# Graph attention and layer norm: the first split of k's weights, two thin matmuls, and the orders of three engines

**Trace summary.** One profiled execution on the slowest core, in us unless ns is written; L12 is line 12 of the kernel. 1 busy time (PEld: TensorE's weight loads), 2 busy tenths in 40 slices (PEclk: granted clock), 3 DMA queues, 4 the chain that ended last, 5 costly groups with the idle time before them and its releaser, 6 DMA issues.

```text
span 119.2 us, 3410 instructions; the slowest of 8 cores (116.8 to 119.2 us)
## 1 busy us (share of the span) xinstructions
PE 110.1 (92%) x1458; PEld 87.1 (73%) x1458; DVE 76.8 (64%) x113; ACT 64.8 (54%) x107; POOL 49.8 (42%) x59
## 2 busy tenths in 40 slices
PE   7996999999999999999899999999999999797920
PEld 5753588888887888888587788878888787675920
DVE  0322849293938979529558998899967594705461
ACT  4205234828720076007859089825675879946961
POOL 1000000000000680399999969448946955030340
PEclk9999999999999999999999999999999999999998
DMA  2899998991000057971103013200115005350125
GB/s 75 176 215 298 294 279 293 271 247 61 0 0 5 5 93 138 371 276 50 47 19 74 0 30 92 67 0 5 47 46 160 19 5 154 91 203 13 75 88 176
DMA packets 9183, 13.60 MB, mean 114 GB/s; under 512 B 1360, under 2 KB 3920, under 8 KB 9168
## 3 DMA queue, kind: packets, MB, share of 16 engines
q1 hardware_dynamic: 8736, 12.99, 38.8%
q10 hardware_dynamic: 432, 0.39, 1.0%
HBM read 9.18 MB, written 2.10 MB: 95 GB/s over the span
## 4 chain that ended last, share of the span: by engine, by line
PE 58%; DMA 13%; POOL 11%; ACT 6%; issue 4%; DVE 3%; SPq 2%; POOLq 0%; DVEq 0%; ACTq 0%
PE ps_r L798 8%; PE ps_r L799 7%; PE ps_r L800 7%; DMA x_raw<-in_xT 7%; DMA resid<-in_x 6%; PE ps_s L880 5%; PE ps_r L920 5%; POOL x_raw L349 5%; PE ps_r L916 4%; PE ps_r L917 4%; PE ps_r L899 4%; PE ps_s L814 3%; PE ps_s L819 2%; PE ps_s L824 2%; ACT w_stage L464 2%
## 5 line engine op out<-in xcount | busy, mean ns | idle before, releaser
L342 POOL TENSOR_TENSOR x_raw<-x_raw,row_max 128x1024 f32<-128x1024 f32 x8 | 15.9, 1998 | 40.1 <-DVE row_max L639 40.1
L464 ACT COPY w_stage<-w_stage 32x512 f32<-32x512 f32 x32 | 19.7, 616 | 12.9 <-DVE w_stage L655 9.0
L349 POOL TENSOR_TENSOR x_raw<-x_raw,row_inv 128x1024 f32<-128x1024 f32 x8 | 15.2, 1904 | 0.0
L655 DVE STREAM_TRANSPOSE w_stage<-x_raw 128x1024 f32<-128x1024 f32 x8 | 9.8, 1228 | 8.0 <-POOL x_raw L349 8.0
L916 PE MATMUL ps_r<-wo_hi,oT_hi 128*128 128x512 f32 (+1 forms) x36 | 13.1, 371 | 0.8 <-ACT oT_hi L471 0.8
L454 ACT ACTIVATE x_raw<-x_raw 128x1024 f32<-128x1024 f32 x8 | 8.4, 1057 | 9.0 <-POOL x_raw L342 8.9
L917 PE MATMUL ps_r<-wo_lo,oT_hi 128*128 128x512 f32 (+1 forms) x36 | 12.9, 366 | 0.0
L798 PE MATMUL ps_r<-wv_hi,x_hi 128*128 128x512 f32 x32 | 12.9, 404 | 0.0
L799 PE MATMUL ps_r<-wv_lo,x_hi 128*128 128x512 f32 x32 | 12.5, 390 | 0.0
L800 PE MATMUL ps_r<-wv_hi,x_lo 128*128 128x512 f32 x32 | 12.5, 390 | 0.0
L358 POOL TENSOR_TENSOR resid<-resid,bo_rows 128x512 f32<-128x512 f32 x8 | 10.2, 1286 | 5.4 <-DMA resid<-in_x 5.4
(11 more groups left out here) (86 smaller groups left out, 225.5 us busy)
## 6 DMA issues: line engine op xcount, KB each, us to landing
resid<-in_x SPq DMA_DIRECT2D x4, 512.0 KB, 9.0
w_stage<-w_stage SPq DMA_DIRECT2D x32, 64.0 KB, 2.0
x_raw<-in_xT SPq DMA_DIRECT2D x7, 256.0 KB, 8.5
out<-resid SPq DMA_DIRECT2D x7, 256.0 KB, 2.0
w_stage<-in_Wk SPq DMA_DIRECT2D x4, 256.0 KB, 8.5
w_stage<-in_Wv SPq DMA_DIRECT2D x4, 256.0 KB, 6.9
x_raw<-in_Wo SPq DMA_DIRECT2D x4, 256.0 KB, 5.6
w_stage<-in_Wq SPq DMA_DIRECT2D x3, 256.0 KB, 8.8
```

The lines of the kernel that those rows point to most:

```text
L342: nc.gpsimd.tensor_tensor(scores[p % SB], scores[p % SB], row_max[:, p % SB, :].unsqueeze(2).to_broadcast([P, HEADS, NODES]), ALU.subtract ...
L349: nc.gpsimd.tensor_tensor(scores[p % SB], scores[p % SB], row_inv[:, p % SB, :].unsqueeze(2).to_broadcast([P, HEADS, NODES]), ALU.mult).th ...
L464: nc.scalar.copy(probsT[p % 2][quadrant(b, h), h], blocksT[p % 2][quadrant(b, h), h]).then_inc(diag_copied, 1)
L655: nc.vector.transpose(blocksT[p % 2], scores[p % SB].rearrange("p j (h k) -> p h j k", h=2)).then_inc(blocksT_ready, 1)
```

**Timings so far.**

| what | value |
|---|---|
| time, median of 3 runs | 121.28 us (121.22 to 126.11) |
| profiled execution: its own time, span | 121.06 us, 119.2 us |
| spans of the 8 cores | 116.8 to 119.2 us |
| PE busy | 110.1 us (92%) |
| VectorE, ScalarE, POOL busy | 76.8, 64.8, 49.8 us |
| DMA | 13.60 MB |

**Computes.**

```python
# x (128, 64, 512), adj (128, 64, 64), weights 512x512, 16 heads of 32
q, k, v = heads(x @ Wq + bq), heads(x @ Wk + bk), heads(x @ Wv + bv)
scores = jnp.einsum('bhqd,bhkd->bhqk', q, k) * 32 ** -0.5
scores = jnp.where(adj[:, None] == 0, -jnp.inf, scores)
attn = jax.nn.softmax(scores, axis=-1)
y = x + jnp.einsum('bhqk,bhkd->bhqd', attn, v).transpose(0, 2, 1, 3).reshape(b, s, 512) @ Wo + bo
out = (y - mean(y)) / sqrt(var(y) + 1e-5)
```

**Modification.** In the first chunk the two thin matmul groups of k are gone and q's three stay. On ScalarE k's first two weight chunks are cast ahead of x's second chunk. The lists of ScalarE, VectorE, POOL and the DMA queue are put in another order; each still holds the same work. The heads of the lists, the last part of POOL's and ScalarE's, and the thin matmuls are shown.

```diff
@@ block.sync
             transpose_across(4)
+            transpose_across(5)
             store(0)
-            transpose_across(5)
             store(1)
@@ block.gpsimd
             shift(1)
+            divide(0)
+            shift(2)
             add_output_bias(0)
-            divide(0)
+            shift(3)
+            divide(1)
+            divide(2)
             add_output_bias(1)
...
             negate_mean(0)
+            divide(4)
+            negate_mean(1)
+            divide(5)
             inverse_deviation(0)
-            negate_mean(1)
-            divide(4)
             inverse_deviation(1)
             shift(6)
-            divide(5)
+            shift(7)
             negate_mean(2)
-            shift(7)
             divide(6)
+            negate_mean(3)
+            divide(7)
             inverse_deviation(2)
-            negate_mean(3)
+            negate_mean(4)
+            negate_mean(5)
             inverse_deviation(3)
-            divide(7)
@@ block.scalar
             split_hi_first_chunk()
-            split_hi(0, 1)
             weight_hi("k", 0)
             weight_hi("k", 1)
+            split_hi(0, 1)
             split_hi(0, 2)
             split_hi(0, 3)
+            split_hi(1, 0)
+            split_hi(1, 1)
             weight_hi("k", 2)
-            split_hi(1, 0)
+            split_hi(1, 2)
+            weight_hi("v", 0)
+            split_hi(1, 3)
             weight_hi("k", 3)
...
             weight_hi("o", 3)
-            k_to_sbuf(4)
             exponential(0)
+            k_to_sbuf(5)
             q_to_sbuf(4)
+            q_to_sbuf(5)
+            q_to_sbuf(6)
             exponential(1)
-            k_to_sbuf(5)
-            q_to_sbuf(5)
-            copy_diagonal(0)
+            exponential(2)
             k_to_sbuf(6)
-            exponential(2)
-            q_to_sbuf(6)
             exponential(3)
             q_to_sbuf(7)
+            copy_diagonal(0)
             k_to_sbuf(7)
...
             exponential(5)
             copy_diagonal(3)
+            attention_hi(2)
             sum_squares(0)
+            attention_hi(3)
             sum_squares(1)
-            attention_hi(2)
-            attention_hi(3)
+            normalise(0)
             copy_diagonal(4)
+            normalise(1)
             exponential(6)
-            normalise(0)
+            exponential(7)
@@ block.vector
             weight_hi("q", 0)
+            weight_lo("q", 0)
             split_lo(0, 0)
-            weight_lo("q", 0)
             weight_lo("k", 0)
+            weight_hi("q", 1)
+            weight_lo("q", 1)
             split_lo(0, 1)
-            weight_hi("q", 1)
             weight_hi("q", 2)
-            weight_lo("q", 1)
+            split_lo(0, 2)
+            weight_lo("q", 2)
             weight_lo("k", 1)
+            split_lo(0, 3)
             weight_lo("k", 2)
@@ block.tensor, project_first
                 def breathe():
-                    if c == 0:
-                        bank = ps_s[:1, CH - 1, :RAMP_COLS] if n == "q" else ps_r[:1, 0, :RAMP_COLS]
-                        nc.tensor.matmul(bank, nc.const_aps.tensor(0.0, [P, 1]), nc.const_aps.tensor(0.0, [P, RAMP_COLS]),
-                                         start=n == "q", stop=n == "q")
+                    if (n, c) == ("q", 0):
+                        nc.tensor.matmul(ps_s[:1, CH - 1, :RAMP_COLS], nc.const_aps.tensor(0.0, [P, 1]),
+                                         nc.const_aps.tensor(0.0, [P, RAMP_COLS]), start=True, stop=True)
...
-                if n == "q":
-                    breathe()
+                breathe()
```

More of the change, by code:

```diff
@@ L382, in _ @@
             shift(1)
+            divide(0)
+            shift(2)
             add_output_bias(0)
-            divide(0)
+            shift(3)
+            divide(1)
+            divide(2)
             add_output_bias(1)
-            shift(2)
             add_output_bias(2)
-            divide(1)
-            shift(3)
-            divide(2)
+            divide(3)
             add_output_bias(3)
@@ L393, in _ @@
             add_output_bias(5)
-            divide(3)
             shift(4)
+            add_output_bias(6)
             shift(5)
-            add_output_bias(6)
             add_output_bias(7)
             negate_mean(0)
+            divide(4)
+            negate_mean(1)
+            divide(5)
             inverse_deviation(0)
-            negate_mean(1)
-            divide(4)
             inverse_deviation(1)
             shift(6)
-            divide(5)
+            shift(7)
             negate_mean(2)
-            shift(7)
             divide(6)
+            negate_mean(3)
+            divide(7)
             inverse_deviation(2)
-            negate_mean(3)
+            negate_mean(4)
+            negate_mean(5)
             inverse_deviation(3)
-            divide(7)
-            negate_mean(4)
             inverse_deviation(4)
-            negate_mean(5)
+            inverse_deviation(5)
             negate_mean(6)
-            inverse_deviation(5)
             inverse_deviation(6)
@@ L506, in _ @@
             split_hi_first_chunk()
-            split_hi(0, 1)
             weight_hi("k", 0)
             weight_hi("k", 1)
+            split_hi(0, 1)
             split_hi(0, 2)
             split_hi(0, 3)
+            split_hi(1, 0)
+            split_hi(1, 1)
             weight_hi("k", 2)
-            split_hi(1, 0)
+            split_hi(1, 2)
+            weight_hi("v", 0)
+            split_hi(1, 3)
             weight_hi("k", 3)
[L515 to L518, removed]
             weight_hi("v", 1)
-            weight_hi("v", 2)
             q_to_sbuf(0)
             weight_hi("o", 0)
+            weight_hi("v", 2)
+            weight_hi("o", 1)
             q_to_sbuf(1)
-            weight_hi("v", 3)
-            weight_hi("o", 1)
             q_to_sbuf(2)
             q_to_sbuf(3)
+            weight_hi("v", 3)
             weight_hi("o", 2)
+            k_to_sbuf(4)
             weight_hi("o", 3)
-            k_to_sbuf(4)
             exponential(0)
+            k_to_sbuf(5)
             q_to_sbuf(4)
+            q_to_sbuf(5)
+            q_to_sbuf(6)
             exponential(1)
-            k_to_sbuf(5)
-            q_to_sbuf(5)
-            copy_diagonal(0)
+            exponential(2)
             k_to_sbuf(6)
-            exponential(2)
-            q_to_sbuf(6)
             exponential(3)
             q_to_sbuf(7)
+            copy_diagonal(0)
             k_to_sbuf(7)
             copy_diagonal(1)
-            copy_diagonal(2)
             attention_hi(0)
             attention_hi(1)
+            copy_diagonal(2)
             exponential(4)
@@ L549, in _ @@
             copy_diagonal(3)
+            attention_hi(2)
             sum_squares(0)
+            attention_hi(3)
             sum_squares(1)
-            attention_hi(2)
-            attention_hi(3)
+            normalise(0)
             copy_diagonal(4)
+            normalise(1)
             exponential(6)
-            normalise(0)
+            exponential(7)
+            copy_diagonal(5)
             sum_squares(2)
-            copy_diagonal(5)
-            exponential(7)
+            attention_hi(4)
             sum_squares(3)
-            normalise(1)
-            attention_hi(4)
             attention_hi(5)
-            normalise(2)
             copy_diagonal(6)
-            normalise(3)
             copy_diagonal(7)
             sum_squares(4)
+            normalise(2)
             attention_hi(6)
             attention_hi(7)
+            normalise(3)
+            sum_squares(5)
             normalise(4)
-            sum_squares(5)
             bring_in_square_root()
@@ L698, in _ @@
             weight_hi("q", 0)
+            weight_lo("q", 0)
             split_lo(0, 0)
-            weight_lo("q", 0)
             weight_lo("k", 0)
+            weight_hi("q", 1)
+            weight_lo("q", 1)
             split_lo(0, 1)
-            weight_hi("q", 1)
             weight_hi("q", 2)
-            weight_lo("q", 1)
+            split_lo(0, 2)
+            weight_lo("q", 2)
             weight_lo("k", 1)
+            split_lo(0, 3)
             weight_lo("k", 2)
+            split_lo(1, 0)
@@ L708, in _ @@
+            split_lo(1, 1)
             weight_hi("q", 3)
-            split_lo(0, 2)
-            split_lo(0, 3)
-            weight_lo("q", 2)
             weight_lo("q", 3)
-            split_lo(1, 0)
+            split_lo(1, 2)
             weight_lo("v", 0)
-            split_lo(1, 1)
+            weight_lo("k", 3)
+            weight_lo("v", 1)
             transpose_biases()
             mark_missing_edges()
-            weight_lo("v", 1)
-            weight_lo("k", 3)
-            split_lo(1, 2)
+            split_lo(1, 3)
@@ L721, in _ @@
             weight_lo("v", 2)
-            weight_lo("o", 0)
             first_k_to_sbuf(0)
-            split_lo(1, 3)
             first_k_to_sbuf(1)
             first_k_to_sbuf(2)
+            weight_lo("o", 0)
```

(38 more changed lines are left out.)

**Forecast.** TensorE was taken to bound the kernel, busy 110.1 of 119.2 us. Head 1.7, middle 0.5 and end 0.7 us made 2.9 us; less 0.9 us for new waits, 2.0 us, so 119.3 us, range 117.8 to 121.3 us.

**After the run.** Run time went down by 2.9%.

The kernel after takes 117.38 us, median of 6 runs; the kernel before took 121.07 us in the runs beside them. The ratio is 0.9707, 95% interval 0.9675 to 0.9738, so 2.9% faster. The forecast was 119.3 us with a range that ended at 117.8 us: the direction was right, the gain of 2.0 us came out 1.8 times as large.

The account below looks back on a forecast made before the run.

Parts of the forecast that it names:

- the head: Start of the kernel: cast order 0.8 us plus thin matmuls 1.4 us, less 0.5 us given back, net 1.7 us.
- The wait for the copy of k in the middle: Middle: TensorE's 0.5 us wait goes, as the divisions no longer stand behind the load of the residual.
- The 0.9 us taken off for new waits in the later lists: Later lists: 0.9 us deducted, as ScalarE's first normalisations stand ahead of copies attention needs, behind two divisions of POOL.
- The end: Near the end: the 0.7 us wait for the attention output's low part goes, with POOL's last division sooner.
- The thin matmuls: k's first chunk, 4.15 us: without thin matmuls three blocks of 0.92 us, 2.76 us, a gain of 1.4 us.
- The cast of k's first weights: At the start TensorE waits 1.2 us for it; cast ahead of x's second chunk, the gain is 0.8 us.
- The 0.5 us given back at the head: Head: k's second low part stands behind x's third chunk, cast from 15.46 us; TensorE may meet it 0.5 us early.

**Why the prediction fell short.**

The main cause of the gain is the order of the later lists of POOL, ScalarE, VectorE and the DMA queue: with them alone the kernel took 118.07 us against 121.04 us, 3.0 of the 3.6 us. About half of that, 1.4 us, is one move in POOL's list, the first division and the third shift ahead of the first output bias: alone it brought 120.81 us to 119.44 us (0.6 to 2.2 us by the interval). Most of the rest is at the end of the kernel: with the later lists alone the time from the fifth pair's attention to the end was 1.2 to 1.5 us shorter on every core, 1.4 us in the mean. That share is read from the traces, and which of the moves there brought it was not run apart.

The prediction divided the gain the other way round. It put the head (k's thin matmuls, and the order of casts and splits at the start) at 1.7 us net and the later lists at 0.3 us net (0.5 for the middle, 0.7 for the end, less 0.9 for new waits). Against the later lists alone the whole kernel after gained only 0.7 us more, 118.07 to 117.38 us, and the later lists gave 3.0 us. The two misses offset each other in part, so that the forecast came as near as 1.9 us by luck.

**The wait for the copy of k in the middle was put at 0.5 us, and it is the term that was most mis-sized: 1.4 us.** The mechanism was right, a division that stood behind the load of the residual. The size was read from TensorE's wait on one core, core 4, and two things were wrong with that. The wait row leaves out part of the loss: on core 4 it says 0.5 us, while the time from first scores to the fifth pair's attention shrank by 0.9 us. The matmuls around it started 0.93 us apart where neighbours start 0.23 us apart, which is 0.7 us lost: the row counts only from the end of the matmul before, and each is shown as 0.39 us long. And core 4 isn't the core that loses most there. The load of the residual let POOL go at 45.8 us on one core and at 49.7 us on another of the same execution. The stretch between the second and third scores was 23.6 us on the luckiest core and 25.2 us on the unluckiest, and the metric takes the slowest core. With that one move in POOL's list it was 23.5 to 23.7 us on all eight. With the new later lists alone the eight spans lay within 0.9 us instead of 2.4 us.

The Trainium skill says in "TensorE: Matmul & The Clock Gate", section "Architectural detail", that ScalarE and VectorE work strictly first in, first out. The trace agrees: a k that TensorE had finished at 51.1 us was copied at 56.90 us, with ScalarE idle for 7.95 us ahead of the four diagonal copies that stood before it in its list.

**The 0.9 us taken off for new waits in the later lists was not there.** The fear was that the first normalisations, ahead of the fifth pair's diagonal copies, would hold attention back. From the third scores to the fifth pair's attention the eight cores took 31.5 to 31.8 us before and 31.5 to 31.7 us after.

**The end was put at 0.7 us and gave 1.4 us.** The wait for the low part of the attention output did go, as said, by the earlier last division; but from the fifth pair's attention to the seventh's core 4 gained 0.96 us, not the 0.7 us of the wait row. A further 0.5 us on core 4, 0.4 us in the mean of the eight cores, lies behind the last attention and wasn't looked for. On core 4 the kernel before had ScalarE in the seventh pair's normalisation (114.94 to 115.75 us) while the last pair's variance was ready at 115.29 us, and its square root came at 115.66 us; in the kernel after the variance was ready at 111.46 us and the root began at 111.49 us. That is 0.3 of the 0.5 us.

**The thin matmuls were put at 1.4 us: about right.** Out alone they brought 121.04 us to 119.64 us, 1.4 us, with an interval from 0.1 to 3.2 us. Out beside the new later lists they brought 118.07 us to 116.95 us, 1.1 us. In the traces k's first chunk went from 4.15 to 2.93 us, 1.2 us: one of its three blocks still stands behind q's last thin pair and takes 1.12 us, where the prediction counted 0.92 us for each.

**The cast of k's first weights was put at 0.8 us: not seen.** With that cast put back behind x's second chunk in the kernel after, the time was 117.25 us, the same within an interval of over 2 us. The wait was real on four cores of the kernel before (0.4 to 1.5 us), but it comes and goes with the landings, and with the new later lists alone a core that waited 1.1 us for it was no slower than the rest, because its q had begun that much sooner.

**The 0.5 us given back at the head was misread.** The prediction took the cast of x at 15.46 us for that of the third chunk, behind which k's second low part now stands. It is the fourth's: the casts of chunks two, three and four began at 10.03, 12.04 and 15.46 us. Something was given back at the head, but elsewhere: the new split order makes q's last low part later, the output weights are asked for at 23.1 instead of 19.6 us (core 5, new order against old), and VectorE's copies of k stand behind their landing. The whole new head with the old later lists took 120.32 us, more than the 119.64 us with the thin matmuls out alone; the kernel after with the old head order took 116.95 us against 117.38 us. Both differences, 0.7 and 0.4 us, lie within their intervals, so that the cost of the new split order is likely and not shown in the times. Its waits are in the traces: 0.3 to 1.8 us on four cores of the one kernel, 0.5 to 2.9 us on three of the other, and none with the old order.

The sum by these runs: 1.1 to 1.4 (thin matmuls) + 1.4 (POOL) + 1.4 (end, from the traces) - 0.4 (output weights, rough) = 3.5 to 3.8 us, against 3.6 us measured.

**What to carry to other kernels.**

On several cores the time is a maximum: look through the same interval on every core, and the one that varies with a landing is the one to take off the path, even if the core on the page shows little of it. Work that needs a load should stand as late as its consumer allows in a list that is executed in order, and never ahead of work whose inputs are ready. When splits or casts are reordered, follow which buffers they free and which loads wait for that; a load asked for 3.5 us later can give back what the order gained.

**What the runs showed of the hardware.**

A pair of thin matmuls (one column against 160, 0.36 us in the chain) cost more than itself: the block of four 512-column matmuls behind it took 1.12 to 1.17 us, and 0.91 us behind another such block, at a granted clock of 1.00, 2.4 GHz, in both places. So two thin pairs cost 1.2 to 1.3 us and not 0.7 us. Taking k's out left the granted clock at 1.00 from 5 to 35 us on all eight cores, both with only that changed and in the kernel after. On one core of the kernel after TensorE stood idle for 2.9 us ahead of the first scores; behind that the granted clock was 0.50 from 36 to 38 us, 1.2 GHz, and the time from the first scores to the second was 5.73 us instead of 4.5 us.
